# Two steps of a fused attention kernel in another order: low parts of P in a row on GpSimd, and weight casts and Wo's product moved into step 13

## The edit

In step 12, the last with P moved by DMA, GpSimd builds the mask and the low part of q before it splits Wo's first half, and subtracts its four low parts of P in a row, with the rope sum behind them. ScalarE casts high parts 5 and 6 ahead of two normalisations. VectorE does its first low part ahead of the rope's table products, and adds y at the end. ScalarE's casts of Wo's second half and of the next wk go from the end of step 12 to step 13, behind its second high part, and TensorE's product with Wo for step 12 goes one product with V earlier in step 13. In steps 13 and 14 one reciprocal goes behind a mask.

```diff
@@ GpSimd, even_step(s); last is true for s = 12
-                split(*todo.pop(0))
-                qk_low(step_rope(s, 0))
                 if last:
                     masks_by_key(s + 2)
+                    qk_low(step_rope(s, 0))
+                    split(*todo.pop(0))
                 else:
+                    split(*todo.pop(0))
+                    qk_low(step_rope(s, 0))
                     split(*todo.pop(0))
                 moved_low(s, POOL_LOWS[0])
                 moved_low(s, POOL_LOWS[1])
...
                 moved_low(s, POOL_LOWS[2])
+                moved_low(s, POOL_LOWS[3])
                 if last:
                     rotated(step_rope(s, 1))
-                moved_low(s, POOL_LOWS[3])
                 qk_low(step_rope(s, 1))
@@ TensorE, light_step(s), s = 13 to 15; has_moved(s - 1) is true for s = 13
                 turn_p(s, 4)
+                if more and has_moved(s - 1):
+                    times_wo(s - 1)
                 times_v(s, 3)
-                if more:
+                if more and not has_moved(s - 1):
                     times_wo(s - 1)
@@ ScalarE, even_step(s)
                 moved_high(s, 4)
-                if not last:
+                if last:
+                    moved_high(s, 5)
+                    moved_high(s, 6)
+                    norm(s + 1, 1)
+                    norm(s + 1, 2)
+                else:
                     split_high(*todo.pop(0))
-                norm(s + 1, 1)
-                moved_high(s, 5)
-                norm(s + 1, 2)
-                moved_high(s, 6)
+                    norm(s + 1, 1)
+                    moved_high(s, 5)
+                    norm(s + 1, 2)
+                    moved_high(s, 6)
                 norm(s + 1, 3)
...
                 o_high(s)
-                for w in todo:
-                    split_high(*w)
@@ ScalarE, light_step(s)
                 p_high(s, 1)
+                if has_moved(s - 1):
+                    for w in step_splits[s - 1][1:]:
+                        split_high(*w)
@@ VectorE, even_step(s); more is false for s = 12
-                times_tables(step_rope(s, 1))
-                add_y(s - 1)
-                moved_low(s, VECTOR_LOWS[0])
+                if more:
+                    times_tables(step_rope(s, 1))
+                    add_y(s - 1)
+                    moved_low(s, VECTOR_LOWS[0])
+                else:
+                    moved_low(s, VECTOR_LOWS[0])
+                    times_tables(step_rope(s, 1))
                 invert(s + 1, 3)
...
                 moved_low(s, VECTOR_LOWS[2])
                 if more:
                     times_tables(step_rope(s + 1, 0))
+                else:
+                    add_y(s - 1)
                 o_low(s)
@@ VectorE, light_step(s), where more is true (s = 13, 14)
+                    mask_max(s + 1, 2)
                     invert(s + 1, 1)
-                    mask_max(s + 1, 2)
```

## The computation

```python
def attention(x, Wq, Wk, Wv, Wo):          # x (2, 1024, 512), 32 heads of 128, 8 key/value heads
    q, k = rope(heads(x @ Wq.T)), rope(heads(x @ Wk.T))
    v = heads(x @ Wv.T)
    scores = q @ k.T / sqrt(128)
    scores = where(abs(i - j) < 128, -inf, scores)     # the band around the diagonal is left out
    return softmax(scores) @ v @ Wo.T
x = layernorm(x + attention(x, Wq, Wk, Wv, Wo))
x = layernorm(x + ffn(x))    # x @ W_base.T + b, and 8 low-rank experts gated by a sparsemax
```

## Baseline

| | before |
|---|---|
| median of 3 runs | 398.35 us (397.9 to 407.84) |
| the profiled execution | 399.46 us |
| span of its slowest core (core 1) | 397.6 us; the cores 392.6 to 397.6 |
| TensorE (PE) busy | 381.3 us (96%) |
| VectorE (DVE), ScalarE (ACT), GpSimd (POOL) busy | 316.5, 263.6, 278.7 us |
| core 1, 322 to 340 us of the span | PE busy 15.97 of 18, POOL 16.15, granted clock 0.91 |
| core 1, 340 to 360 us | PE busy 20.00 of 20, POOL 10.87, granted clock 1.00 |
| core 1, 360 us to the end | PE busy 32.62 of 37.6 |

### Its profile

One profiled execution on the slowest core, in us unless ns is written; L12 is line 12 of the kernel. 1 busy time (PEld: TensorE's weight loads), 2 busy tenths in 40 slices (PEclk: granted clock), 3 DMA queues, 4 the chain that ended last, 5 costly groups with the idle time before them and its releaser, 6 DMA issues.

```text
span 397.6 us, 6128 instructions; the slowest of 8 cores (392.6 to 397.6 us)
## 1 busy us (share of the span) xinstructions
PE 381.3 (96%) x2111; PEld 326.3 (82%) x2111; DVE 316.5 (80%) x570; ACT 263.6 (66%) x424; POOL 278.7 (70%) x241
## 2 busy tenths in 40 slices
PE   8979999998999999999999999999899989999995
PEld 3878898886888988898988888888789877887895
DVE  2589897869797989899897979798779966776644
ACT  3443757656878859595959686776859596676321
POOL 2081747777797969877898878786888889477700
PEclk9989999999999999999999999999999998999998
DMA  7951121672737283746456472636365730430001
GB/s 162 311 188 53 61 71 59 183 188 69 187 112 186 102 195 111 187 127 144 147 156 163 134 208 87 160 98 154 123 175 163 178 88 0 134 107 0 2 0 54
DMA packets 19167, 49.96 MB, mean 126 GB/s; under 512 B 4416, under 2 KB 4928, under 8 KB 19136
## 3 DMA queue, kind: packets, MB, share of 16 engines
q1 hardware_dynamic: 19136, 49.57, 44.9%
HBM read 27.01 MB, written 0.52 MB: 69 GB/s over the span
## 4 chain that ended last, share of the span: by engine, by line
PE 41%; DVE 19%; ACT 10%; POOL 8%; SPq 7%; issue 7%; DMA 6%; ACTq 0%; DVEq 0%
SPq L419 7%; DVE p L1478 4%; ACT p L1122 4%; PE ps_s L662 3%; DVE p_lo L1482 3%; PE ps_s L664 3%; PE ps_s L663 3%; DMA stage<-in_wq 3%; POOL p_lo L515 3%; DVE p L1460 3%; PE ps_r L662 2%; PE ps_r L664 2%; PE ps_r L663 2%; ACT pM_hi L1145 2%; DMA p<-p 2%
## 5 line engine op out<-in xcount | busy, mean ns | idle before, releaser
L1122 ACT ACTIVATE p<-p,neg_max 128x896 f32<-128x896 f32 x64 | 66.6, 1041 | 26.9 <-DVE neg_max L1463 26.5
L515 POOL TENSOR_TENSOR p_lo<-p,pM_hi 128x512 fp32r<-128x512 f32 x48 | 65.6, 1385 | 13.8 <-ACT pM_hi L1145 13.8
L1478 DVE STREAM_TRANSPOSE p<-p 128x896 f32<-128x896 f32 x48 | 51.7, 1093 | 4.0 <-ACT p L1128 3.9
L1128 ACT ACTIVATE p<-p,row_inv 128x896 f32<-128x896 f32 x52 | 52.5, 1036 | 1.1 <-DVE row_inv L1468 1.1
L1460 DVE CUSTOM_DVE_ANT_0 p<-ps_s,mask 128x896 f32<-128x896 f32 x48 | 51.9, 1081 | 1.0 <-PE ps_s L664 0.8
L1145 ACT CAST pM_hi<-p 128x512 fp32r<-128x512 f32 x84 | 47.4, 612 | 6.1 <-DMA p<-p 6.1
L662 PE MATMUL ps_s<-k_hi,q_hi 128*128 128x448 f32 (+2 forms) x128 | 47.9, 375 | 0.2
L663 PE MATMUL ps_s<-k_lo,q_hi 128*128 128x448 f32 (+2 forms) x128 | 47.3, 369 | 0.0
L664 PE MATMUL ps_s<-k_hi,q_lo 128*128 128x448 f32 (+2 forms) x128 | 47.2, 369 | 0.0
L1482 DVE TENSOR_TENSOR p_lo<-p,pM_hi 128x512 fp32r<-128x512 f32 x36 | 45.7, 1271 | 1.5 <-ACT pM_hi L1145 1.5
L491 POOL TENSOR_TENSOR rope_a<-rope_a,rope_s 128x512 f32<-128x512 f32 x27 | 37.5, 1390 | 13.0 <-DVE rope_s L1414 13.0
(11 more groups left out here) (300 smaller groups left out, 1154.8 us busy)
## 6 DMA issues: line engine op xcount, KB each, us to landing
p<-p SPq DMA_DIRECT2D x192, 112.0 KB, 2.3
stage<-in_wq SPq DMA_DIRECT2D x18, 512.0 KB, 3.4
stage<-in_wo SPq DMA_DIRECT2D x16, 512.0 KB, 3.8
stage<-in_wk SPq DMA_DIRECT2D x8, 256.0 KB, 2.9
stage<-in_wv SPq DMA_DIRECT2D x4, 512.0 KB, 3.4
p<-in_xT SPq DMA_DIRECT2D x4, 256.0 KB, 5.6
p<-in_xT SPq DMA_DIRECT2D x2, 512.0 KB, 9.0
stage<-in_wv SPq DMA_DIRECT2D x2, 256.0 KB, 7.5
```

What stands on the lines that cost most here:

```text
L515: nc.gpsimd.tensor_tensor(raw_tile(s, t, p_lo), raw_tile(s, t), high_tile(t).bitcast(F32), ALU.subtract).then_inc(pM_split, 1)
L1122: nc.scalar.activation(row(s, h), row(s, h), ACT.Exp, bias=neg_max[:, s % 2, h:h + 1], scale=SCALE, accum_out=row_sum[:, s % 2, h:h + 1]). ...
L1128: nc.scalar.activation(row(s, h), row(s, h), ACT.Copy, scale=row_inv[:, s % 2, h:h + 1]).then_inc(normed_last, 1)
L1478: nc.vector.transpose(row(s, h), row(s, h)).then_inc(blocks_turned, 1)
```

## A guess before measuring

The prediction took TensorE to bound nearly all of the kernel (381.3 us of a 397.6 us span). Its sum was 398.35 - 1.75 = 396.6 us, with a range of 394.6 to 398.8.

## On the chip

The edit saved 0.59% of the run time.

| | before | after |
|---|---|---|
| median time | 398.31 us | 395.65 us (395.02 to 396.37) |
| ratio after / before | | 0.9941, 95% interval 0.9923 to 0.996 |
| span of the slowest core | 397.6 us | 394.1 us (core 4; the cores 390.4 to 394.1) |
| from the last rope product of step 12 to the end, median of 8 cores | 74.04 us (73.93 to 74.13) | 71.73 us (71.29 to 71.86) |

What follows compares the result with a forecast made beforehand.

Steps and rivals of the forecast that it cites:

- Step 12 is one of the few places where the chain of waits leaves TensorE: Step 12: TensorE bounds nearly all of the kernel, but here GpSimd holds the last product with V, until 332.31 us.
- GpSimd was the limit, and its last low part would end 3.3 us earlier: Step 12: low parts start at about 323.1 instead of 324.75 us, without the 1.69 us rope sum between; done near 329.0.
- The step gains only 1.5 to 2 us, as VectorE and ScalarE are close behind: Step 12: VectorE's last low part ends at 330.0 to 330.6, ScalarE's normalisation stays at 330.06; first transpose 1.5 to 2 us earlier.
- Step 13 passes the gain on, and nothing is counted for the casts and for Wo's product: After step 12: gain passed on; 1.6 us of casts free two high parts but push step 14's exponentials, counted as nothing.
- The rival: Step 13: casts delay exponentials and Wo's low parts, TensorE waits, its clock drops; about 400.5 us. No separate chance given.

## Afterwards

### Why the prediction was right, and where a term was mis-sized

The main cause of the measured gain is that, in step 12, GpSimd no longer held the last product with V. On the median core the first transpose of step 13 came 1.78 us earlier (7.38 instead of 9.16 us after the start of TensorE's last rope product in step 12). With GpSimd's old order put back alone, it came at 9.19 us again and the run ended 1.66 us later than with the change. It lasts to the end because the casts of Wo and wk were moved too. Without that move step 13 takes 1.30 us longer, and 1.1 of the 2.3 us are lost.

The prediction named 396.6 us (394.6 to 398.8), a gain of 1.75 us that is all made in step 12; the kernel took 395.65 us, from 398.31. On the traces the gain is 2.31 us: 1.78 in step 12, 0.45 in step 13 and 0.20 behind step 14 (medians, which do not add up exactly). The first is what the sum had, the other two are not in it.

- **Step 12 is one of the few places where the chain of waits leaves TensorE: a misreading.** TensorE is busy for 96% of the span, but the page of the kernel before gives it 41% of that chain. What held is narrower: in step 12 TensorE stood idle for the low parts, 1.75 us ahead of the first one on core 1.
- **GpSimd was the limit, and its last low part would end 3.3 us earlier: right in kind, too large.** From the last rope product it ended at 6.20 us instead of 8.77 on the median core, 2.6 us earlier. On the changed kernel's slowest core the four low parts end 6.8 us after the first high cast starts; the forecast amounted to 6.5. The row of four took 6.09 us.
- **What this leaves out is ScalarE's part.** The forecast let GpSimd's row run through as soon as the first high part was cast. In the kernel before, the seventh high cast, which the fourth low part needs, ended only at 329.11 us on core 1, where the forecast has GpSimd done near 329.0:

```profile
328.51 0.60 ACT L1145 CAST pM_hi<-p 128x512 fp32r<-128x512 f32 x1
```

  Casting the last two high parts ahead of the normalisations brought this cast from 6.63 to 4.77 us after the start of the first one. With the rope sum alone moved in the kernel before, ScalarE in its old order, GpSimd stood idle for 0.27 to 1.12 us ahead of its fourth low part, waiting for that cast. In the changed kernel with ScalarE's old order the first transpose would come 8.4 us after the first high cast or later, instead of 7.97. This is an estimate: 6.71 us to the start of the fourth low part, 1.29 us for it, and 0.4 us from its end to the transpose. No run put ScalarE's order back alone.
- **The step gains only 1.5 to 2 us, as VectorE and ScalarE are close behind: right.** Measured 1.78 us. VectorE's last low part was to end 0.6 to 1.2 us earlier; it did by 0.89 us (6.75 us after the rope product instead of 7.64). It ends 0.55 us later than GpSimd's, and the chain of waits goes through VectorE. With VectorE's order put back alone the first transpose came at 8.45 us on the median core, a loss of about 1 us. ScalarE's last normalisation ended 7.58 us after the first high cast started, before and after; it did not move, as forecast.
- **Step 13 passes the gain on, and nothing is counted for the casts and for Wo's product: this is the term that was mis-sized.** Step 13 became 0.45 us shorter, and "nothing" hid a larger number: with the casts put back alone step 13 took 17.41 us, against 16.11 with the change and 16.56 before. The reason is a link that the prediction missed. ScalarE casts q behind GpSimd's rope sum, and its output cast, the two weight casts and step 13's first high part stand in line behind that. A rope sum that comes later relative to the first transpose pushes the whole line. In the changed kernel, q's cast (L1112) still comes late, but only the output cast (L1153) separates it from the high part (L1138); the weight casts (L1180) come after. ScalarE's timeline, core 4:

```profile
330.44 0.62 ACT L1112 CAST q_hi<-rope_a 128x512 fp32r<-128x512 f32 x1 [0.92 <-POOL rope_a L491]
330.97 0.58 ACT L1153 CAST oT_hi<-ps_o 128x512 fp32r<-128x512 f32 x1
331.44 0.59 ACT L1138 CAST pM_hi<-ps_t 128x512 fp32r<-128x512 f32 x1
...
333.46 0.59 ACT L1138 CAST pM_hi<-ps_r 128x512 fp32r<-128x512 f32 x1 [1.42 <-PE ps_r L769]
333.94 1.05 ACT L1180 CAST wo_hi<-stage 128x1024 fp32r<-128x1024 f32 x1
334.89 0.62 ACT L1180 CAST wk_hi<-stage 128x512 fp32r<-128x512 f32 x1
```

  The first high part starts 1.5 us after the first transpose (329.92). In the kernel before, the same core had the weight casts ahead of the high part, which started 2.15 us after the first transpose (331.60):

```profile
331.80 0.59 ACT L1149 CAST oT_hi<-ps_o 128x512 fp32r<-128x512 f32 x1 [1.61 <-PE ps_o L809]
332.29 1.06 ACT L1176 CAST wo_hi<-stage 128x1024 fp32r<-128x1024 f32 x1
333.24 0.62 ACT L1176 CAST wk_hi<-stage 128x512 fp32r<-128x512 f32 x1
333.75 0.59 ACT L1134 CAST pM_hi<-ps_t 128x512 fp32r<-128x512 f32 x1
```

  Across the kernels the length of step 13 follows this start (medians of 8 cores, us):

| kernel | first high part, after the first transpose | step 13 |
|---|---|---|
| the change with GpSimd's old order | 0.68 | 16.10 |
| the change | 1.53 | 16.11 |
| before | 2.15 | 16.56 |
| the change with the casts put back | 3.01 | 17.41 |
| before, with only the rope sum moved | 3.34 | 17.74 |

  In the last three rows step 13 takes 14.4 us more than this start, in the first two it no longer depends on it. With Wo's product alone put back, the start is 1.53 us as with the change and step 13 takes 16.28. So of the 0.45 us, the earlier start gives 0.28 and the place of Wo's product the rest. The casts alone put back cost 1.30 us because the rope sum now comes late and they stand in line behind it.

- **The moves are not additive.** The kernel before with the rope sum alone moved behind the low parts gained 0.99 us in step 12, lost 1.18 us in step 13, and took 398.73 us beside 398.80 (ratio 0.9995, 0.9977 to 1.0014). Such an edit gives the whole of its gain back one step later.
- **The rival (late exponentials and Wo's low parts make TensorE wait in step 13, and its clock drops) came about in its first half only.** On cores 1 and 4 the first exponential of step 14 began 5.48 us after the first transpose instead of 4.70, and Wo's low parts were done at 7.68 instead of 4.35 us. TensorE used the first of them at 9.4 us. Step 13 still became shorter, and TensorE's granted clock in it was 1.00 on all eight cores.
- **The 0.20 us behind step 14 were not in the forecast.** In the kernel before, TensorE's first transpose of y near the end of step 15 waits for VectorE's scaling of y, and VectorE's instruction takes longer there. Before and after, core 4:

```profile
372.02 1.28 POOL L476 TENSOR_TENSOR wq_lo<-stage,wq_hi 128x512 fp32r<-128x512 f32 x1
372.73 0.85 DVE L1513 TENSOR_SCALAR y<-y,mv,rstd 128x512 f32<-128x512 f32 x1
...
369.53 1.28 POOL L476 TENSOR_TENSOR wq_lo<-stage,wq_hi 128x512 fp32r<-128x512 f32 x1
370.57 0.55 DVE L1523 TENSOR_SCALAR y<-y,mv,rstd 128x512 f32<-128x512 f32 x1
```

  GpSimd's subtraction beside it began 0.71 us earlier before and 1.04 us earlier after. GpSimd is ahead by this much because its last normalisation in step 14 starts 0.31 us earlier, and that one waits for a reciprocal of VectorE which came 0.31 us earlier. In step 14 the change put a mask ahead of a reciprocal in VectorE's list, and both later masks came 0.6 to 0.7 us sooner. The instruction took 0.80 to 0.88 us on all cores of the two kernels without this swap and 0.55 to 0.58 in the six with it, whichever other part was put back. What is left open is a run that undoes the swap alone.

### What to carry to other kernels

When several engines feed one consumer in a fixed order, write down the end of each one's last contribution: taking the first out of the way is worth only the distance to the second (here, without VectorE's new order, 0.7 of the 1.8 us on the median core). Check too that what the first one needs is there in time: here its last operation would have waited for a cast on a third engine. When an operation is pushed back to let another pass, follow its result to the next engine's queue and see what waits in line behind it: here a rope sum moved back by one low part cost 1.18 us a step later, and moving two weight casts out of that line was worth 1.1 of the 2.3 us. Where single runs differ by more than the effect, measure in the trace from an event just ahead of the change to the end, on every core.

### What the runs showed of the hardware

VectorE's and GpSimd's subtractions of 128x512 float32 slow each other when they run together. On VectorE the same instruction took 0.68 us alone and 1.69 us behind a GpSimd one (cores 3 and 0 of the run with VectorE's order put back), and on GpSimd the rope sum took 1.27 us where it began after VectorE's subtractions had ended and 1.74 us where it began beside one (cores 3 and 1 of the kernel before with the rope sum alone moved). The Trainium skill, "SBUF — State Buffer", section "SBUF: two separate sides", says of the port pair that the two engines share that a VectorE operation with two SBUF inputs and a GpSimd operation that reads SBUF block one another for whole instructions, so that the one that starts first decides; the two cores agree: where VectorE's instruction began 0.13 us behind GpSimd's it took 1.0 us longer than where it began 0.34 us ahead of it. VectorE's table products, which read one operand from PSUM, took 0.67 to 0.70 us beside GpSimd's low parts throughout, and the page's rule on two SBUF inputs agrees with it. The scaling of y by VectorE in step 15 shows the same pattern: it ended about 0.3 us behind GpSimd's subtraction in both kernels, and so took 0.85 us where that one ended 0.57 us after its start and 0.55 us where it ended 0.24 us after it.

The granted clock fell for a while on some cores and not on others near the end of step 12 or at the start of step 13, and its price depended on what TensorE was bound by then. Before, core 1 ran at a mean of 0.76 from 326 to 333 us, a part of it at the lower level of 1.2 GHz. TensorE had stood idle for 1.75 us up to 326.04; core 4 had the same idle time and stayed at 1.00, the level of 2.4 GHz. The stretch of core 1 to the end was no longer than that of the others (74.09 us against a median of 74.04). Its slower matmuls filled time in which TensorE otherwise waited for the low parts: these waits add up to 2.03 us on core 1 and 2.86 us on core 4. With the changed kernel's rope sum put back between the low parts, core 5 ran at 0.66 from 327 to 331 us, in a stretch bound by TensorE, and step 13 took 1.58 us longer than on the other cores.
